# A four-layer graph network on one core: sweeps in pairs, the gates' first layer a step ahead, stored strips, and another split of the gate moves

## The chip, the cores and the metric

The kernel runs on one core of a Trainium2 chip, in one launch. The metric is the device time in microseconds (us). TensorE (PE) multiplies, VectorE (DVE), ScalarE (ACT) and GpSimd (POOL) work element by element, SyncE (SP) issues most of the DMAs; GpSimd issues the DMAs whose rows go to computed places.

## The reference

Four layers act one after the other on 6250 nodes of 64 features, over 200000 edges whose destinations are sorted. Ahead of each stands a layer norm with a relu, behind each the result is added to x.

```python
edge_index = jnp.stack([src, dst])
h = jnp.maximum(_layernorm(x, axis=-1), 0.0)
x = x + _L0_gnn_ref(h, src, dst, W1, b1, W2, b2)       # gcn, twice: segment_sum(h[src] * norm_out) * norm_in @ W + b
...
x = x + _L1_gnn_ref(h, ...)                            # attention: softmax over each node's edges, segment_sum(weights * edges)
...
x = x + _L2_gnn_ref(h, edge_index, ...)                # twice: x @ w_self + b + mean over in-edges @ w_s2d + mean over out-edges @ w_d2s
...
# L3: gated by the edges' attributes
    x_t = _mlp2(x, W1n, b1n, W2n, b2n)
    e_t = _mlp2(edge_attr, W1e, b1e, W2e, b2e)         # leaky_relu(v @ W1 + b1, 0.1) @ W2 + b2
    msgs = x_t[src] * e_t * dp_scale
    aggregated = jax.ops.segment_sum(msgs, dst, num_segments=num_nodes)
    out = x + aggregated * res_w                       # then a layer norm of its own
```

## The kernel before

**Layout.** The nodes are 49 blocks of 128 (NT = 49), 49 blocks are 7 groups of 7 (NBLK = NB = 7), the edges 196 groups of 1024. Sums over edges are matrix products with 0/1 matrices ("hot" strips, built by comparing indices with a ramp) or with the 6272 x 6272 adjacency matrix of edge counts, which is built once and kept in HBM in bf16.

**Stages.** Between two stages stands a barrier of all engines (`end_phase`). In order of time: loads; *rank* (26 strips of 8192 edges: rank of each edge within its block); *sort* (49 strips); *build* (one strip of the adjacency matrix and one of its transpose per block of 128 nodes); norms; sweeps 0 and 1 (layer 0); attention scores (*attend*) and peaks; *gather* (`l1_gather`, the attention sums); for layer 2 a node product, sweeps 2 and 3, another product, sweeps 4 and 5; *layer 3* (`l3_blocks`); output.

**The gates.** The layer-3 MLP of the edge attributes runs beside the rank (two groups per strip and pair of strips, 52 calls of 128x1024) and the sort (46 calls). A group goes through `gate_hidden` (PE, L505 and L506; the attributes come by SP's load at L497), `gate_scale` (ACT, L513: 0.1 x), `gate_bend` (DVE, L517: the maximum), `gate_out` (PE, L525 and L531) and `gate_store` (ACT, L539 and its DMA at L541). In `turn` of the rank, PE issues per strip: hidden twice, the rank products of the strip before (L611), out twice. DVE has in its queue for a strip: a comparison (L591), a scan of 4096 columns (L593, the long one), a product (L599), and the two bends; one stands behind the scan's end and one ahead of the next scan. Per strip SP loads four arrays of 512 KB and the attributes (2 x 256 KB), ScalarE stores two gates of 512 KB, and a part of the table of rows is zeroed (1 MB). Buffers of the MLP are two deep.

**The gate moves.** The gates lie in edge order in `gate_d` and are wanted by place in `gate_b`. `move_gates` (L191 to L217) does this on GpSimd in 49 rounds; a round loads 4 groups (L196), copies their indices (L204) and issues 32 indirect stores (L211), 8 per group. A round's loads wait until the stores out of the same buffers have landed. Which rounds run in which stage stands in `MOVES`: 8 in the build, 5 in each of sweeps 0 and 1, 15 in attend, 4 in each of sweeps 2 to 5. A stage doesn't end before its rounds are issued. Layer 3 begins when all have landed.

**A sweep** (`sweep_short`) multiplies the 49 blocks of h (as three bf16 pieces, L1521 and L1526) with the adjacency matrix. It has 7 turns of 7 blocks; SP loads one piece of 1568 KB per block (L1494 or the line for adj_s) into a ring of four. After each turn ACT and DVE take the sums out of PSUM, PE multiplies them by the weights (`product`, L1536 and L1539; the one of turn i - 1 behind block 1 of turn i, the last one at the end), DVE scales them, and in sweeps with a tail also does bias, norm, relu and the split into pieces (`tail_nodes`) for the next use. The second convolution of layer 0 multiplies the pieces (`other`) that the tail of the first writes; both sweeps of a layer-2 convolution multiply the same pieces.

**Gather and layer 3** both go over the 49 blocks. Each block needs a hot strip of 128 x 6400 (25 pairs of slices, `hot[J % 3]` in the gather and `hot[J % 2]` in layer 3), which DVE builds in two instructions of 3072 and 3328 columns (L2957, L3299). In layer 3 each block has 7 units (U = 7): PE gathers (L3346), DVE multiplies by the gates (L3315) and takes the remainder (L3306), GpSimd takes a further one (L3395), PE scatters with the hot strip (L3361). SP loads per unit 224 KB of gates and per block one row strip of 1568 KB.

## Time and profile before

| | us |
|---|---|
| median of 3 runs | 5998.64 (5997.0 to 6001.39) |
| the profiled execution, own time | 5995.88 |
| its span in the profile | 5994.3 |

| stretch of the profiled execution | from | to |
|---|---|---|
| rank | 113 | 597 |
| sort | 598 | 984 |
| build | 1005 | 1585 |
| sweeps 0 and 1 | 1645 | 2190 |
| attend | 2280 | 3126 |
| gather | 3197 | 3974 |
| sweeps 2 and 3 | 4057 | 4590 |
| sweeps 4 and 5 | 4626 | 5160 |
| layer 3 | 5254 | 5942 |

Over the whole span PE is busy 4534.2 us (76%), DVE 3681.7 (61%), ACT 2143.0 (36%), GpSimd 3127.3 (52%), and the DMA moves 253 GB/s in the mean. Times in the rows further down are us from the span's start. An average over the span says little here, since each stage has another limit; read a stretch by itself, then look which engine stands idle in it, and behind which name. "Idle before <- X" means that the engine stood still ahead of the instruction and that X ended last of what it waited for; "issue" means that nothing in the profile explains the time. The granted clock is TensorE's, as a share of its full speed.

### The profile page before, as it was taken

The page shows a single profiled execution, that of the slowest core. Times are in us where ns is not written, and L with a number is a line of the kernel's source. Part 1 is how long each engine was busy: PE and PEld are TensorE (multiplying, and loading weights), DVE is VectorE, ACT ScalarE, POOL GpSimd, SP SyncE. Part 2 cuts the span into 40 slices and gives each one's busy share as a digit, 9 for nine tenths or more (in the row PEclk, how much of TensorE's full clock was granted, in tenths as well). Part 3 has the DMA queues.
Part 4 walks back from the last instruction along what each step waited for, and adds up shares of the span by engine and source line. Part 5 has one row for each costly group of instructions (what it writes and reads, how often), then busy time and mean ns, then how long its engine had stood idle before and what let it go on. Part 6 is the DMA issues. An engine that isn't in the chain of part 4 may idle for free. (4 is left out here: it accounts for less than half of the span.)

```text
span 5994.3 us, 148242 instructions
## 1 busy us (share of the span) xinstructions
PE 4534.2 (76%) x58935; PEld 3127.9 (52%) x58935; DVE 3681.7 (61%) x4093; ACT 2143.0 (36%) x5695; POOL 3127.3 (52%) x2864
## 2 busy tenths in 40 slices
PE   1555776877498987988975888858898989767664
PEld 0444665666344453444435887754445445466664
DVE  5777998988611127666658999970011002299997
ACT  0222224888400007888875777740000000100000
POOL 0000002888575727777725887836371736067775
PEclk9666998999798978999997998979997999689998
DMA  5887665877498948888853555529895989366664
GB/s 146 256 254 228 222 227 216 314 309 307 174 368 301 356 165 320 329 327 317 325 197 150 208 207 205 210 86 339 302 363 203 369 301 360 110 212 233 230 230 140
DMA packets 526191, 1516.51 MB, mean 253 GB/s; under 512 B 70918, under 2 KB 382281, under 8 KB 459209
## 3 DMA queue, kind: packets, MB, share of 16 engines
q1 hardware_dynamic: 433226, 1355.76, 62.7%
q0 software_dynamic: 65856, 102.87, 5.1%
q10 hardware_dynamic: 26656, 51.39, 2.3%
q8 instruction: 340, 5.57, 0.4%
q14 instruction: 113, 0.92, 0.0%
HBM read 1084.81 MB, written 425.00 MB: 252 GB/s over the span
## 5 line engine op out<-in xcount | busy, mean ns | idle before, releaser
L211 POOL DMA_INDIRECT gate_b<-mv_rows,mv_idx x1568 | 1769.2, 1128 | 518.1 <-issue 480.4
L3150 POOL TENSOR_TENSOR g_msg<-g_msg 128x455 f32<-128x455 f32 x343 | 543.5, 1595 | 169.5 <-DVE g_msg L2992 169.5
L3117 ACT ACTIVATE g_msg<-g_psg,g_expw 128x64 f32<-128x64 f32 x2401 | 532.8, 363 | 163.7 <-PE g_psg L3063 159.1
L3395 POOL TENSOR_TENSOR q_msg<-q_msg 128x448 f32<-128x448 f32 x343 | 487.0, 1429 | 161.2 <-DVE q_msg L3306 161.2
L1575 DVE COPY high<-ps_h 128x512 f32<-128x512 f32 x42 | 29.0, 691 | 865.3 <-PE ps_l L1526 865.3
L1521 PE MATMUL ps_h<-ring,h 128*128 128x512 bf16 (+1 forms) x2058 | 432.1, 363 | 105.1 <-DMA ring<-adjT_s 83.0
L1562 ACT COPY low<-ps_l 128x448 f32<-128x448 f32 x42 | 22.3, 532 | 1364.4 <-PE ps_l L1526 1364.4
L1521 PE MATMUL ps_h<-ring,other 128*128 128x512 bf16 (+1 forms) x2058 | 431.8, 363 | 68.0 <-DMA ring<-adjT_s 46.7
L841 POOL IOTA f_spare_i<- 128x8 int32 x1 | 0.1, 134 | 915.3 <-POOLq L106 915.3
L196 POOL DMA_DIRECT2D mv_rows<-gate_d x196 | 111.9, 571 | 533.7 <-issue 440.0
L1521 PEld LDWEIGHTS ps_h<-ring,h 128*128 128x128 bf16 x2058 | 194.0, 100 | 326.5 <-issue 144.3
L1521 PEld LDWEIGHTS ps_h<-ring,other 128*128 128x128 bf16 x2058 | 194.1, 100 | 289.1 <-issue 107.5
L2992 DVE TENSOR_TENSOR g_msg<-g_msg 128x455 f32<-128x455 f32 x343 | 321.8, 959 | 22.5 <-ACT g_msg L3120 18.5
L2682 PE MATMUL b_psl<-b_work,b_wa 128*14 128x512 f32 (+1 forms) x686 | 323.9, 554 | 11.3 <-DVE b_work L2618 7.5
L981 ACT ACTIVATE m_strip<-m_ps 128x896 bf16<-128x896 f32 x343 | 309.0, 936 | 45.6 <-PE m_ps L956 45.6
L2618 DVE SCALAR_TENSOR_TENSOR b_work<-b_work,b_psz 128x512 f32<-128x512 f32 (+1 forms) x343 | 215.7, 629 | 167.1 <-ACT b_work L2730 166.7
L3063 PE MATMUL g_psg<-h,g_rows 128*128 128x64 bf16 x7203 | 292.6, 200 | 10.2 <-issue 10.2
L3306 DVE TENSOR_TENSOR q_msg<-q_msg 128x448 f32<-128x448 f32 x343 | 294.3, 858 | 0.0
L3346 PE MATMUL q_psg<-h,q_rows 128*128 128x64 bf16 x7203 | 274.2, 195 | 19.8 <-DVE q_iota L3291 19.8
L3063 PEld LDWEIGHTS g_psg<-h,g_rows 128*128 128x128 bf16 x7203 | 277.7, 103 | 12.5 <-issue 11.0
L3346 PEld LDWEIGHTS q_psg<-h,q_rows 128*128 128x128 bf16 x7203 | 261.2, 99 | 21.1 <-DVE q_iota L3291 20.0
L3384 ACT COPY q_outs<-q_pso 128x192 f32<-128x192 f32 x49 | 15.6, 318 | 695.1 <-PE q_pso L3361 695.1
(396 smaller groups left out, 10669.8 us busy)
## 6 DMA issues: line engine op xcount, KB each, us to landing
ring<-adjT_s SPq DMA_DIRECT2D x196, 1568.0 KB, 9.5
ring<-adj_s SPq DMA_DIRECT2D x98, 1568.0 KB, 9.0
adj_s<-m_strip SPq DMA_DIRECT2D x49, 1568.0 KB
adjT_s<-m_strip SPq DMA_DIRECT2D x49, 1568.0 KB
g_rows<-src_hot SPq DMA_DIRECT2D x49, 1568.0 KB, 10.9
g_rowd<-dloc_d SPq DMA_DIRECT2D x49, 1568.0 KB, 6.7
q_rows<-src_hot SPq DMA_DIRECT2D x49, 1568.0 KB, 6.6
q_gates<-gate_b SPq DMA_DIRECT2D x343, 224.0 KB, 3.2
```

Of the source, the lines that this page charges most:

```text
L211: nc.gpsimd.indirect_dma_start(gate_b, bass.IndirectOffsetOnAxis(ap=mv_idx[:, b, k:k + 1], axis=0), mv_rows[:, b, k * D:(k + 1) * D], None ...
L981: nc.scalar.activation(unit_of(j, u), rows, ACT.Copy, accum_out=part).then_inc(act_out, 1)
L1521: nc.tensor.matmul(sums(ps_h[:, bank, h], h), mine[:, k, 0:P], moving(t, h), start=k == 0, stop=k == NT - 1)
L2618: nc.vector.scalar_tensor_tensor(out=work[0:ch, b, 0:w], in0=work[0:ch, b, 0:w], scalar=0.5, in1=ps_z[0:ch, b, 0:w], op0=ALU.subtract, op1 ...
L2682: nc.tensor.matmul(ps_l[:, J % 2, 0:w], wa[:, u, :], work[:, ring(J, u), 0:w], start=u == 0, stop=u == U - 1, skip_group_check=True).then_ ...
L2992: nc.vector.tensor_tensor(msg[:, b, 1, :], msg[:, b, 0, :], upper(b, 0), ALU.subtract).then_inc(rest, 1)
L3063: mm = nc.tensor.matmul(ps_g[:, b, k * D:(k + 1) * D], rows_s[:, J % 2, n * P:(n + 1) * P], h3[:, n, part * D:(part + 1) * D], start=part ...
L3117: nc.scalar.activation(msg[:, b, 0, k * C1:k * C1 + D], ps_g[:, b, k * D:(k + 1) * D], ACT.Copy, scale=expw[:, J % 2, n:n + 1])
L3150: nc.gpsimd.tensor_tensor(msg[:, b, 2, :], msg[:, b, 1, :], upper(b, 1), ALU.subtract).then_inc(last, 1)
L3306: nc.vector.tensor_tensor(msg[:, b, 1, :], msg[:, b, 0, :], upper(b, 0), ALU.subtract).then_inc(rest, 1)
L3346: mm = nc.tensor.matmul(ps_g[:, b, k * D:(k + 1) * D], rows[:, J % 2, n * P:(n + 1) * P], h3[:, n, part * D:(part + 1) * D], start=part == ...
L3395: nc.gpsimd.tensor_tensor(msg[:, b, 2, :], msg[:, b, 1, :], upper(b, 1), ALU.subtract).then_inc(last, 1)
```

## The change

There are five parts.

1. *Rank and sort.* The first layer of a gate group (`gate_hidden` on PE, `gate_scale` on ACT) is issued one step ahead: behind the second layer of the group that had its buffer, and ahead of the rank products. The last turn is written out by itself.
2. *Moves.* The build has no rounds; sweeps 0 and 1 have 7 each in place of 5, sweeps 2 to 5 have 5 each in place of 4. Attend keeps 15.
3. *Sweeps in pairs.* `sweep` with its `sweep_short` becomes `sweep_pair` with `sweep_pair_short`: two sweeps in one block, with no barrier between them. The ring runs on from the first into the second, the weights of both are loaded ahead, and the last product of the first sweep stands behind block 1 of the second. Where the first sweep has a tail whose pieces the second multiplies (layer 0), PE waits in the second sweep's first turn for `ready`, one step of it per block. GpSimd runs the rounds of both one after the other.
4. *Gather.* The slices 15 to 24 of every hot strip (128 x 2560 in bf16, 640 KB) are stored in HBM, in `dst_hot`, from SP's queue between the row load and the load of `dst_row`. DVE waits for the store before it writes over the buffer (three strips deep).
5. *Layer 3.* DVE builds only slices 0 to 14, in one instruction of 3840 columns at unit 2; SP loads the other ten at unit 5 of the block before, after that block's predecessor has been scattered. PE's first scatter of a block also waits for the load. In the first block the load waits for five of the six pieces, and the first gate loads stand behind it.

```diff
-MOVES = {"build": (0, 8), "sweep0": (8, 13), "sweep1": (13, 18), "attend": (18, 33), "sweep2": (33, 37), "sweep3": (37, 41),
-         "sweep4": (41, 45), "sweep5": (45, 49)}
+MOVES = {"sweep0": (0, 7), "sweep1": (7, 14), "attend": (14, 29), "sweep2": (29, 34), "sweep3": (34, 39),
+         "sweep4": (39, 44), "sweep5": (44, 49)}
...
+    KEPT = 15
+    dst_hot = dram("dst_hot", (NT, P, (NT2 // GP - KEPT) * P * GP), BF16)
...
-                def turn(i, first, fresh):
+                def turn(i, first, last):
                     for b in range(2):
                         for m in range(2):
-                            n = i * 4 + (2 * b + m)
-                            gate_hidden(pe, gates, n, m, i * 32 + (16 * b + 16), first and b == 0)
-                        if not (first and b == 0):
-                            rank(i if b else i - 1, 1 - b, fresh and not (b and not first))
-                        for m in range(2):
                             gate_out(pe, gates, i * 4 + (2 * b + m), m, first and b == m == 0)
...
+                            if not (last and b == 1):
+                                gate_hidden(pe, gates, i * 4 + (2 * b + m + 2), m, i * 32 + (16 * b + 32), False)
+                        rank(i, b, first)
...
                 def _(pool):
                     nc.gpsimd.iota(iota_i[:], pattern=[[1, P], [0, GP]], base=P, channel_multiplier=0).then_inc(pl, 1)
-                    move_gates(pool, "build")
...
+                    turn(0, 0, True)
+                    for m, job in enumerate(jobs):
+                        if job.tail is not None:
+                            tail_loads(sp, tiles_of[m], job.tail)
+                    for m in range(2):
+                        with sp.Fori(1 - m, NBLK) as i:
+                            turn(m, i, False)
...
+                    def program(m):
+                        def turn(i, bank):
+                            fresh = isinstance(i, int) and i == 0
+                            for kb in range(NBLK):
+                                if m == 1 and fresh and follows:
+                                    pe.wait_ge(ready, kb + 1)
+                                swept(m, i, kb, bank)
+                                if kb == 1 and not (m == 0 and fresh):
+                                    product(*((m - 1, NBLK - 1) if fresh else (m, i - 1)))
+                        alternating(pe, m, turn)
+                    program(0)
+                    program(1)
+                    product(1, NBLK - 1)
...
+                    for m in range(2):
+                        move_gates(pool, f"sweep{n0 + m}")
...
                             row_s(i, J + 1)
+                            hot_kept(i, J + 1)
...
+                    def hot_kept(i, J):
+                        sp.wait_ge(hots, number(i, J, 1) * 2)
+                        sp.nop(nofuse=True)
+                        line = dst_hot[bass.ds(number(i, J), 1)].rearrange("a p f -> p (a f)")
+                        sp.dma_start(line, hot[J % 3][:, KEPT:NT2 // GP].rearrange("p g v k -> p (g v k)")) \
+                            .then_inc(hot_out[J % 3], 16)
...
                             dve.wait_ge(scat, chunk(i, J - 2))
+                            dve.wait_ge(hot_out[J % 3], i * 64 + 16 * (J // 3))
...
+                            if u == 5 and not final:
+                                if J > 0:
+                                    sp.wait_ge(scat, chunk(i, J))
+                                strip(i, J + 1)
...
                                 if u == 2:
-                                    spread(i, J + 1, slice(0, 12), J == 0)
-                                if u == 4:
-                                    spread(i, J + 1, slice(12, NT2 // GP), J == 0)
-                    spread(0, 0, slice(0, 12), True)
-                    spread(0, 0, slice(12, NT2 // GP), True)
+                                    spread(i, J + 1, slice(0, KEPT), J == 0)
+                    spread(0, 0, slice(0, KEPT), True)
...
                         if u == 0:
-                            pe.wait_ge(hots, i * 8 + (2 * J + 2))
+                            pe.wait_ge(hots, i * 4 + (J + 1))
+                            pe.wait_ge(hots_in[J % 2], i * 32 + (16 * (J // 2) + 16))
```

TensorE, one strip of the rank, before: `e_ps_vr` is the first layer's sum (from the attributes `e_attrr`), `e_ps_er` the second layer's, `r_ps` the rank's.

```order
L525 MATMUL e_ps_er<-e_b2,e_one 128x512 x2
L531 MATMUL e_ps_er<-e_w2,e_hidr 128x64 x16
L505 MATMUL e_ps_vr<-e_one,e_b1 128x512
L506 MATMUL e_ps_vr<-e_attrr,e_w1 128x512
L505 MATMUL e_ps_vr<-e_one,e_b1 128x512
L506 MATMUL e_ps_vr<-e_attrr,e_w1 128x512
L505 MATMUL e_ps_vr<-e_one,e_b1 128x512
L506 MATMUL e_ps_vr<-e_attrr,e_w1 128x512
L505 MATMUL e_ps_vr<-e_one,e_b1 128x512
L506 MATMUL e_ps_vr<-e_attrr,e_w1 128x512
L611 MATMUL r_ps<-halves,h3 128x2 x32
L525 MATMUL e_ps_er<-e_b2,e_one 128x512 x2
```

The same strip in the changed kernel:

```order
L527 MATMUL e_ps_er<-e_b2,e_one 128x512 x2
L533 MATMUL e_ps_er<-e_w2,e_hidr 128x64 x16
L507 MATMUL e_ps_vr<-e_one,e_b1 128x512
L508 MATMUL e_ps_vr<-e_attrr,e_w1 128x512
L507 MATMUL e_ps_vr<-e_one,e_b1 128x512
L508 MATMUL e_ps_vr<-e_attrr,e_w1 128x512
L527 MATMUL e_ps_er<-e_b2,e_one 128x512 x2
L533 MATMUL e_ps_er<-e_w2,e_hidr 128x64 x16
L507 MATMUL e_ps_vr<-e_one,e_b1 128x512
L508 MATMUL e_ps_vr<-e_attrr,e_w1 128x512
L507 MATMUL e_ps_vr<-e_one,e_b1 128x512
L508 MATMUL e_ps_vr<-e_attrr,e_w1 128x512
L613 MATMUL r_ps<-halves,h3 128x2 x32
```

The four first-layer pairs stood together behind both second layers; now two stand behind each second layer, and they belong to the next strip's groups.

GpSimd, the build, before: the round's loads into `mv_rows`, the copies of indices, the stores into `gate_b`.

```order
L899 IOTA m_iota_i 128x256
L196 DMA mv_rows<-gate_d 128x512
L204 COPY mv_idx<-gidx 128x8
L196 DMA mv_rows<-gate_d 128x512
L204 COPY mv_idx<-gidx 128x8
L196 DMA mv_rows<-gate_d 128x512
L204 COPY mv_idx<-gidx 128x8
L196 DMA mv_rows<-gate_d 128x512
L204 COPY mv_idx<-gidx 128x8
L211 DMA gate_b<-mv_rows,mv_idx 308352x64 x32
L216 UNCONDITIONAL_BRANCH
```

And in the changed kernel, from the build's start to the next stage:

```order
L905 IOTA m_iota_i 128x256
L902 UNCONDITIONAL_BRANCH
L225 UNCONDITIONAL_BRANCH
L104 ISA x2
L104 COMPARE_AND_BRANCH
L190 UNCONDITIONAL_BRANCH
L1140 UNCONDITIONAL_BRANCH
L104 UNCONDITIONAL_BRANCH
L104 ISA
L1684 UNCONDITIONAL_BRANCH
L1686 MEMSET upto 128x128
```

The rounds are gone from here; the first one (written out, since it has no buffers to wait for) now stands at the start of sweep 0.

DVE in layer 3, around the building of a hot strip, before:

```order
L3306 TENSOR_TENSOR q_msg<-q_msg 128x448
L3299 TENSOR_TENSOR q_hot<-q_iota,ids 128x3072
L3315 TENSOR_TENSOR q_msg<-q_psg,q_gates 128x448
L3306 TENSOR_TENSOR q_msg<-q_msg 128x448
L3315 TENSOR_TENSOR q_msg<-q_psg,q_gates 128x448
L3306 TENSOR_TENSOR q_msg<-q_msg 128x448
L3299 TENSOR_TENSOR q_hot<-q_iota,ids 128x3328
L3315 TENSOR_TENSOR q_msg<-q_psg,q_gates 128x448
L3306 TENSOR_TENSOR q_msg<-q_msg 128x448
```

And in the changed kernel:

```order
L3372 TENSOR_TENSOR q_msg<-q_psg,q_gates 128x448
L3363 TENSOR_TENSOR q_msg<-q_msg 128x448
L3356 TENSOR_TENSOR q_hot<-q_iota,ids 128x3840
L3372 TENSOR_TENSOR q_msg<-q_psg,q_gates 128x448
L3363 TENSOR_TENSOR q_msg<-q_msg 128x448
L3372 TENSOR_TENSOR q_msg<-q_psg,q_gates 128x448
L3363 TENSOR_TENSOR q_msg<-q_msg 128x448
L3372 TENSOR_TENSOR q_msg<-q_psg,q_gates 128x448
L3363 TENSOR_TENSOR q_msg<-q_msg 128x448
```

One comparison of 3840 columns stands at unit 2, and none at unit 4.

## Rows read from the trace of the kernel before

**Rows 1.** Stretches: length, then busy us of each engine, TensorE's granted clock, DMA share.
```profile
113.00:597.00 484.00, 277.78 (x2912) 205.18 (x2912) 381.78 (x156) 112.42 (x152) 0.00 (x0) 0.66 0.86 248
598.00:984.00 386.00, 289.75 (x4192) 241.64 (x4192) 346.01 (x342) 105.32 (x141) 0.00 (x0) 0.91 0.61 228
1005.00:1585.00 580.00, 445.85 (x7203) 363.00 (x7203) 494.54 (x248) 481.20 (x882) 491.02 (x321) 0.94 0.78 302
...
1914.00:2190.00 276.00, 245.88 (x1666) 124.70 (x1666) 50.02 (x105) 5.18 (x14) 171.49 (x200) 0.93 0.90 324
...
3197.00:3974.00 777.00, 640.05 (x14406) 607.23 (x14406) 729.98 (x884) 576.26 (x2891) 597.05 (x441) 0.90 0.55 205
4057.00:4318.00 261.00, 240.91 (x1666) 123.21 (x1666) 17.28 (x35) 3.72 (x7) 135.84 (x160) 0.96 0.93 334
...
5254.00:5942.00 688.00, 479.85 (x9604) 448.00 (x9604) 627.90 (x786) 15.60 (x49) 532.83 (x441) 0.96 0.64 223
```

**Rows 2.** DVE's groups in the rank: count, busy, mean ns, idle before, releasers.
```profile
L517 DVE TENSOR_TENSOR e_hidr<-e_ps_vr,e_hidr 128x1024 f32<-128x1024 f32 x52 | 63.6, 1224 | 91.6 <-ACT e_hidr L513 91.6
```

**Rows 3.** Stretches inside two strips of the rank, columns as in rows 1.
```profile
303.79:311.30 7.51, 2.38 (x47) 2.19 (x44) 7.51 (x2) 1.86 (x4) 0.00 (x0) 0.89 0.99 365
311.30:314.30 3.00, 0.36 (x2) 0.32 (x4) 2.97 (x4) 0.00 (x0) 0.00 (x0) 0.50 0.03 10
314.30:322.22 7.92, 7.62 (x78) 5.39 (x74) 4.20 (x3) 3.15 (x5) 0.00 (x0) 0.65 1.02 232
322.22:330.30 8.08, 2.12 (x34) 1.96 (x34) 8.08 (x2) 1.16 (x3) 0.00 (x0) 0.77 0.99 355
...
332.30:340.77 8.47, 8.39 (x60) 5.46 (x61) 4.65 (x5) 2.25 (x3) 0.00 (x0) 0.53 1.03 225
```

**Rows 4.** DVE's groups in the sort stage, columns as in rows 2.
```profile
L517 DVE TENSOR_TENSOR e_hids<-e_ps_vs,e_hids 128x1024 f32<-128x1024 f32 x46 | 56.2, 1222 | 27.0 <-ACT e_hids L513 26.4
```

**Rows 5.** GpSimd's timeline, build's end: start, us, operation, idle before.
```profile
1583.75 0.96 POOL L211 DMA_INDIRECT gate_b<-mv_rows,mv_idx  x1 [0.30 <-issue]
1595.18 0.21 POOL L1650 MEMSET upto<- 128x128 f32 x1 [10.46 <-POOLq L106]
```

**Rows 6.** The stretch behind the build's last stores, columns as in rows 1.
```profile
1581.00:1585.00 4.00, 0.00 (x0) 0.00 (x0) 0.00 (x0) 0.00 (x0) 2.90 (x3) 0.50 0.07 25
```

**Rows 7.** GpSimd's timeline in the first two sweeps: starts of rounds, last store.
```profile
1645.45 0.60 POOL L196 DMA_DIRECT2D mv_rows<-gate_d  x1 [49.57 <-issue]
...
1690.01 0.59 POOL L196 DMA_DIRECT2D mv_rows<-gate_d  x1
...
1915.31 0.59 POOL L196 DMA_DIRECT2D mv_rows<-gate_d  x1 [33.29 <-issue]
...
2150.03 0.97 POOL L211 DMA_INDIRECT gate_b<-mv_rows,mv_idx  x1 [0.30 <-issue]
```

**Rows 8.** GpSimd's indirect stores: in the first two sweeps, then in the build.
```profile
L211 POOL DMA_INDIRECT gate_b<-mv_rows,mv_idx x320 | 312.9, 978 | 110.2 <-issue 97.5 <-DMA mv_rows<-gate_d 11.3 <-POOL mv_idx L204 0.7
...
L211 POOL DMA_INDIRECT gate_b<-mv_rows,mv_idx x256 | 435.3, 1701 | 79.9 <-issue 78.2 <-DMA mv_rows<-gate_d 1.2 <-DMA gate_b<-mv_rows,mv_idx 0.3
```

**Rows 9.** DVE's timeline at the end of the second sweep.
```profile
2188.45 0.62 DVE L1234 TENSOR_TENSOR h_all<-h_all,tl_rstd 128x448 f32<-128x448 f32 x1
```

**Rows 10.** TensorE's timeline between the third and the fourth sweep.
```profile
4310.50 0.43 PE L1536 MATMUL ps_y<-w,high 128*128 128x64 f32 x2 [1.25 <-DVE high L1576]
...
4311.13 0.43 PE L1536 MATMUL ps_y<-w,high 128*128 128x64 f32 x2
...
4331.82 5.39 PE L1521 MATMUL ps_h<-ring,h 128*128 128x512 bf16 x14 [15.91 <-DMA ring<-adj_s]
```

**Rows 11.** DVE's groups in layer 3, by shape.
```profile
L3315 DVE TENSOR_TENSOR q_msg<-q_psg,q_gates 128x448 f32<-128x448 f32 x343 | 210.5, 614 | 55.0 <-PE q_psg L3346 47.6 <-DMA q_gates<-gate_b 7.0
L3299 DVE TENSOR_TENSOR t_all<-q_iota,ids 128x3328 bf16<-128x3328 bf16 x25 | 47.0, 1879 | 0.0
...
L3299 DVE TENSOR_TENSOR t_all<-q_iota,ids 128x3072 bf16<-128x3072 bf16 x25 | 43.7, 1748 | 0.0
```

More of the change, by code:

```diff
@@ L636, in take, with turn @@
                     copy.then_inc(taken, 1)
-                def turn(i, first, seconds):
+                def turn(i, first, last, seconds):
                     for b in range(2):
-                        for m in range(2):
-                            gate_scale(act, gates, i * 4 + (2 * b + m), m, first and b == 0)
-                        if not (first and b == 0):
-                            take(i if b else i - 1, 1 - b, seconds[b])
                         for m in range(2):
@@ L744, in sort, with turn @@
                     mm.then_inc(sorted_s, 1)
-                def turn(i, first, with_gates=True):
+                def turn(i, first, with_gates=True, last=False):
                     for b in range(2):
-                        if with_gates:
-                            gate_hidden(pe, gates, i * 2 + b, b, i * 16 + 16, first)
+                        if with_gates and not (last and b == 1):
+                            gate_hidden(pe, gates, i * 2 + (b + 1), 1 - b, i * 16 + (16 + 16 * b), first and b == 0)
                         sort(i, b, first)
@@ L752, in turn @@
                             gate_out(pe, gates, i * 2 + b, b, first and b == 0)
+                gate_hidden(pe, gates, 0, 0, 16, True)
                 turn(0, True)
-                with pe.Fori(1, PAIRS) as i:
+                with pe.Fori(1, PAIRS - 1) as i:
                     turn(i, False)
+                turn(PAIRS - 1, False, last=True)
                 for i in range(PAIRS, NT // 2):
@@ L765, in take, with turn @@
                                    ps_s[:, b, 0:2 * NT].rearrange("p (a k) -> p a k", a=2)).then_inc(taken, 1)
-                def turn(i, first, with_gates=True):
+                def turn(i, first, with_gates=True, last=False):
                     for b in range(2):
-                        if with_gates:
-                            gate_scale(act, gates, i * 2 + b, b, first)
+                        if with_gates and not (last and b == 1):
+                            gate_scale(act, gates, i * 2 + (b + 1), 1 - b, first and b == 0)
                         take(i, b)
@@ L1598, in _ @@
-                    if tail is not None:
-                        s = Steps(dve, t.chain)
-                        tail_bias(dve, t, tail, s)
-                    every(dve, turn)
+                            s = Steps(dve, t.chain)
+                            tail_bias(dve, t, tail, s)
+                        every(dve, m, turn)
+                    program(0)
+                    program(1)
                 @block.gpsimd
                 def _(pool):
-                    move_gates(pool, f"sweep{n}")
+                    for m in range(2):
+                        move_gates(pool, f"sweep{n0 + m}")
@@ L2884, in l1_gather @@
             rowd_in = sem("g_rowd_in")
+            hot_out = [sem(f"g_hot_out{b}") for b in range(3)]
             def upper(b, part):
```

235 lines of the change are left out of this document (128 added, 107 removed).

## The prediction, made before the changed kernel was run

> **What bounds the kernel now.** The kernel is a chain of stages with a barrier between any two, so I read it by stage: first the table of stretches, to see in each which engine or the DMA is nearly full; then, where none is, the groups of instructions with what ended the idle time before them; then the timelines at the seams. In the rank stage nothing is full: DVE is busy 382 of 484 us, the DMA at 0.86, TensorE at 278 with a granted clock of 0.66 [rows 1]; DVE's idle time is 91.6 us ahead of 52 instructions, all ended by ScalarE's L513 [rows 2]. In the sort DVE is busy 346 of 386 us and loses 26.4 to the same line [rows 1, 4]. In the sweeps TensorE is busy 246 of 276 or 241 of 261 us beside a DMA share of 0.90 to 0.93, and between two sweeps it stands for 15.9 us [rows 1, 10]. In the gather and in layer 3 DVE is full (730 of 777, 628 of 688) [rows 1]. GpSimd does not end a sweep: its last round of gate moves there ends at 2151 [rows 7] and the second sweep at 2189 [rows 9].
>
> **Rank: minus 60.** Strips start every 18.5 us (the windows of rows 3 are cut where a strip's scan starts, at 303.79, 322.22 and 340.77). PE now runs the first layer of a group behind the second layer of the group before, so its bend finds L513 long done: what is taken away is at most the 91.6 us, 3.5 per strip, and DVE's own work is 381.78 / 26 = 14.7 us. The next thing late is the DMA. In the strip that begins at 303.79 it was at 0.99 for 7.51 us, at 0.03 for 3.00 and at 1.02 for 7.92, so 15.6 us of full DMA; in the next 8.0 + 0.0 + 8.7 = 16.8, nearly nothing in the 2 us left out [rows 3]. The hole of 2 to 3 us in each is where everything waits for the scan; it closes, and the strip falls to the DMA's mean, 16.2, or a little less since shares over 1 cannot be whole: 16.1. That is 2.36 x 25 = 59, with the first strip's share 60. Bounds: 88 if DVE sets the pace (91.6 x 25/26), and 46 if a strip loses only 1.8 us, the hole not quite closed. The attribute load of the next strip stands behind the row loads in SP's queue, and the first layer now needs it earlier; that is a rival below. TensorE was busy 2.4 + 0.4 + 7.6 = 10.4 us of the first of these strips [rows 3], so it is not next.
>
> **Sort: minus 25.** 26.4 us ahead of 46 bends [rows 4], the DMA at 0.61 and TensorE at 290 of 386 [rows 1]: nothing is ready to take their place but the last group's wait. Bounds -27 and -15.
>
> **Build: minus 4.** The building's pace is ScalarE's (481 of 580 [rows 1]), and the moves ride beside it. The last move starts at 1583.75 [rows 5], and the stage's stores have left the DMA by 1581, behind which its share is 0.07 [rows 6]. So the stage's end comes 1 to 4 us sooner, and a few blocks that the moves' DMA had lengthened give 1 or 2 more; bounds -14 (if the whole 10.5 us of idle time behind the last move [rows 5] are the moves' own) and 0. If those 10.5 us do belong to them, the same stands at the new last round, ahead of the barrier of the first pair, and the two cancel.
>
> **First pair of sweeps: plus 117.** This is the step on which the sign could hang. Ten rounds become fourteen. A round is 4 loads, 4 copies and 32 indirect stores; each store is 0.97 us with 0.30 idle ahead of it [rows 7], so 32 x 1.27 = 40.6 is a floor. The first round of a sweep, which finds its buffers empty, takes 1690.01 - 1645.45 = 44.6. The five of the second sweep run from 1915.31 to 2151.0, 235.7 us; less 44.6, the other four take 47.8 each [rows 7]. After the change nothing stops GpSimd at the seam. Without it the two sweeps would end near 2165 (2189 less the seam). GpSimd: 44.6 + 10 x 47.8 + 3 x 46 (an estimate between the two, for those with no sweep beside them) = 660.6 from 1645.45, so 2306. The stage ends at 2189.07 now [rows 9]: +117. The floor, 14 x 40.6 = 569, would give 2214, +25, but no round here was at it; fourteen like the first give 2270, +81. Above: 14 x 48.5 = 679 is +135, with the 10.5 at the end +145. I keep +95 to +130 for my own case.
>
> **Second and third pair: minus 21 each.** The seam: the last matrix product of a sweep ends 1.25 us before 4310.50 and the next sweep begins at 4331.82 [rows 10]: 22.6 us. The last product (seven tiles, 0.63 from one to the next [rows 10], 4.4 us) stays on TensorE, behind the second block of the next sweep. What goes is the barrier, the weights' load and the first ring load. The first block took 5.39 us at the low clock, where a block at the full clock is about 2.8; +2.6. So 22.6 - 4.4 + 2.6 = 20.8. In a sweep the DMA is at 0.93 beside a TensorE of 241 in 261 [rows 1], so a ring that runs on fills the seam but doesn't run much ahead: bounds -24 and -12. GpSimd has 10 rounds here, 44.6 + 9 x 47.8 = 475 from 4057, which ends at 4532, ahead of the pair's new end (4590 - 21). It is close enough to name (36 us of room), not to price.
>
> **Gather: plus 1.** One store of 640 KB per block. DVE is the bound and the DMA at 0.55 with 205 GB/s [rows 1]: 15.9 us per block hold 3.25 MB, with 0.66 MB more it is 10.5 us of full DMA. The new wait is DVE's, for the store of three blocks ago, and the store sits in SP's queue between two row loads that are issued a block ahead. Bounds -1 and +6.
>
> **Layer 3: minus 68.** Per block DVE builds the hot strip in two instructions, 1.748 and 1.879 us [rows 11], 3.63 in all. The 256 elements between them cost 0.131 us, so 3840 elements cost 1.879 + 512 x 0.00051 = 2.14. Saved: 3.63 - 2.14 = 1.49 per block, x 48 = 71.5; I take 68, since a block in which DVE waits for TensorE anyway gives less, and the first strip costs a little once. What is late next: DVE idles 47.6 us for TensorE and 7.0 for gates [rows 11], and TensorE is busy 480 of 688; a block is 14.0 us, with the DMA at 0.64 of it 9.0 us for 3.1 MB (223 GB/s [rows 1]); 0.66 MB more make 10.9, under the new 12.6. The strip's load waits for the scatter of the block before and has most of a block to land. Bounds: -85 (a hot instruction also blocks GpSimd's additions, whose 533 us are 10.9 per block) and -50 (the wait for TensorE grows by a third of what is saved).
>
> **Sum.** -60 - 25 - 4 + 117 - 21 - 21 + 1 - 68 = -81. The profiled execution took 5995.9 us, so 5915; it lies 2.8 under the median of the runs (5998.6), so I predict 5918.
>
> **Weighed against the Trainium skill.** The page "DMA: Bandwidth & Descriptors", section Specifications, gives some 358 GB/s from HBM per core. The first window of rows 3 moved 365 GB/s at a share of 0.99, the last 232 at 1.02. By the page's figure the strip's bytes (2.7 + 0.03 + 1.8 MB in those windows) need 12.8 us, an estimate, the DMA is no bound, and the rank would give 88; by the row's share it is one. "SBUF — State Buffer", section "SBUF: two separate sides", says that GpSimd can't write the descriptors of its own DMAs while DVE is in one of its two-port modes. That speaks for taking the rounds from the build, and the trace agrees so far: 1701 ns a store there, 978 in the first two sweeps [rows 8]. It speaks against the fourteen rounds only if the pair's DVE work blocks as the build's does.
>
> **Rivals.**
> 1. *The rank is bound by DVE, not by the DMA.* For: in the windows with a share over 1 only 232 GB/s moved, so the share may count waiting. Against: the hole is all the DMA has free. It gives 28 more: 5890.
> 2. *Layer 3 gives half.* The strip's load pushes the gates' loads back on SP's queue and DVE waits for gates at the start of each block, 0.7 us x 48 = 34: 5952.
> 3. *The first layer ahead gains nothing.* The attribute load stands behind 2 MB of rows, and the bend waits for it as it did for L513; the rank's 60 stay: 5978. For: the DMA is full when it is issued. Against: attributes have a ring of their own, a strip deep.
> 4. *Slower: GpSimd's rounds stretch.* Stores in the build take 1.70 us and 0.31 of idle time [rows 8], so a round there is 32 x 2.01 + 7 = 71 us. In the pair they would have to rise from 47.8 to 47.8 + 81 / 13 = 54 us each to eat the gain. At 57 it is 5918 + 13 x 9.2 = 6038. For: the tails' DVE work and all the ring's transfers lie beside them, as in the build. Against: the rounds in just this company took 47.8, and DVE is busy only 50 of 276 us [rows 1].
> 5. *GpSimd doesn't bind.* Its rounds run near the floor once nothing competes: the pair ends at 2214, 92 sooner: 5826.
>
> **Chances.** Forecast 0.55, rival 1 0.17, rival 2 0.10, rival 3 0.05, rival 4 0.05, rival 5 0.03, anything else 0.05, half of it slow. The forecast's own range, from the bounds added as independent, is 5893 to 5945. Rivals 1 and 2 are in the range, the far ends of 3, 4 and 5 out: 5875 to 5963. About 0.2% (12 us) is what a measurement of this kernel can tell from no change; faster 0.90, same 0.04, slower 0.06.
>
> **What would show it.** Right: strips of the rank 16.1 us apart with no hole in the DMA's share and DVE's idle time ended by the DMA or TensorE; a stretch after 2165 in which only GpSimd works, until about 2306; one pair's seam with no pause over 2 us on TensorE; layer-3 blocks of 12.6 us. Wrong: rounds of over 50 or under 46 us; strips at 14.9 or at 18.4; a DVE wait for gates or for the scatter's matmuls over 1 us per block in layer 3; a pause of the ring at 2 or more blocks behind a seam. What would turn the sign is the length of the rounds alone.

## The result, and the profile after

| | us |
|---|---|
| before, median of 3 runs | 5998.6 (5997.0 to 6001.4) |
| changed kernel, median of 3 runs | 5938.2 (5927.8 to 5953.6) |
| ratio | 0.9894, 95% interval 0.9865 to 0.9924 |
| profiled execution of the changed kernel, own time; span | 5953.6; 5951.9 |

The change makes the kernel 60 us faster; I had said 81. The time is in the range (5875 to 5963) and between the forecast (5918) and rival 2. The executions of the changed kernel lie 26 us apart, and the profiled one is the longest of the three, so the stages below are read against its own gain of 42 us and not against 60.

The stages of the changed kernel, as stretches (length, then busy us of PE, PEld, DVE, ACT and GpSimd, granted clock, DMA share, GB/s); those of before are rows 1:

```profile
114.00:513.00 399.00, 279.31 (x2912) 203.81 (x2912) 381.71 (x156) 111.41 (x153) 0.00 (x0) 0.64 1.00 300
515.00:870.00 355.00, 270.41 (x4192) 223.98 (x4192) 343.18 (x342) 105.68 (x141) 0.00 (x0) 0.97 0.66 248
888.00:1465.00 577.00, 448.20 (x7203) 369.29 (x7203) 494.07 (x248) 482.28 (x882) 0.77 (x1) 0.93 0.66 272
1535.00:2031.00 496.00, 480.31 (x3290) 243.59 (x3290) 89.41 (x175) 8.38 (x20) 356.27 (x411) 0.98 0.99 359
2031.00:2170.00 139.00, 5.40 (x42) 4.14 (x42) 7.03 (x15) 0.55 (x2) 105.43 (x124) 0.51 0.14 46
2257.00:3163.00 906.00, 767.12 (x9799) 368.32 (x9800) 565.94 (x939) 758.59 (x1424) 588.17 (x602) 0.94 0.80 298
3236.00:4013.00 777.00, 640.64 (x14406) 607.75 (x14406) 730.68 (x885) 578.71 (x2891) 598.08 (x442) 0.90 0.68 247
4107.00:4602.00 495.00, 476.03 (x3262) 243.61 (x3290) 57.44 (x109) 6.92 (x13) 333.04 (x386) 0.98 0.98 354
4663.00:5162.00 499.00, 481.99 (x3262) 246.18 (x3290) 64.54 (x134) 8.34 (x20) 333.81 (x387) 0.96 0.97 351
5253.00:5902.00 649.00, 473.04 (x9604) 442.34 (x9604) 587.43 (x741) 15.64 (x49) 481.37 (x441) 0.96 0.83 292
```

and, of before, attend, which rows 1 left out:

```profile
2250.00:3126.00 876.00, 755.36 (x9800) 364.29 (x9800) 563.65 (x940) 758.79 (x1425) 589.24 (x602) 0.97 0.82 309
```

The same by stage, from the first to the last product of TensorE or to the next stage's first operation, one profiled execution each (the last column is what the working of the prediction gave):

| stage | before | after | difference | predicted |
|---|---|---|---|---|
| rank and sort, with the places behind them | 889.1 | 774.4 | -114.7 | -85 |
| build | 592.2 | 586.8 | -5.4 | -4 |
| norms and first pair | 595.2 | 722.4 | +127.2 | +117 |
| attend | 837.9 | 868.5 | +30.6 | 0 |
| gather | 768.8 | 768.7 | -0.1 | +1 |
| second pair | 509.1 | 494.8 | -14.3 | -21 |
| third pair | 506.6 | 497.9 | -8.7 | -21 |
| layer 3 | 685.1 | 627.7 | -57.4 | -68 |
| all the rest | 610.3 | 610.7 | +0.4 | 0 |

Three things are to be seen. The rank went down further than I had said, to 399 us, with a DMA share of 1.00. Between 2031 and 2170 hardly anything works but GpSimd (105 us busy of 139, DVE 7, TensorE 5): this is the forecast stretch. And attend, which the change doesn't touch, lost 31 us at a granted clock of 0.94 instead of 0.97.

The first pair, on GpSimd's timeline (start, us, operation) and then TensorE's, where the stage ends:

```profile
1529.23 0.76 POOL L198 DMA_DIRECT2D mv_rows<-gate_d  x1 [53.45 <-issue]
```

```profile
2191.49 0.97 POOL L213 DMA_INDIRECT gate_b<-mv_rows,mv_idx  x1 [0.30 <-issue]
```

```profile
2197.44 1.67 PE L1818 MATMUL ps_xn<-ident,h_all 128*64 128x128 f32 x7 [159.95 <-PEq L106]
```

From 1529.23 to 2192.46 the fourteen rounds take 663.2 us; the working had 660.6. The three rounds with no sweep beside them took 44.4 to 45.7 us each, the others 46.9 to 49.0.

The rank, as rows 2 and 3 had it (DVE's bends; then two stretches of 15 us):

```profile
L519 DVE TENSOR_TENSOR e_hidr<-e_ps_vr,e_hidr 128x1024 f32<-128x1024 f32 x52 | 63.7, 1225 | 7.0 <-ACT e_hidr L515 4.4
```

```profile
303.00:318.00 15.00, 8.48 (x54) 5.37 (x52) 14.81 (x7) 3.05 (x3) 0.00 (x0) 0.55 1.04 312
318.00:333.00 15.00, 10.92 (x167) 8.50 (x166) 14.42 (x7) 5.52 (x9) 0.00 (x0) 0.77 1.03 308
```

The 91.6 us of rows 2 are 7.0. DVE is busy 14.4 to 14.8 of each 15 us: a strip now takes 14.9 or 15.3 us.

Layer 3, DVE's groups (those of before are rows 11, without this one of before: the remainders):

```profile
L3306 DVE TENSOR_TENSOR q_msg<-q_msg 128x448 f32<-128x448 f32 x343 | 294.3, 858 | 0.0
```

```profile
L3363 DVE TENSOR_TENSOR q_msg<-q_msg 128x448 f32<-128x448 f32 x343 | 305.8, 892 | 0.0
L3372 DVE TENSOR_TENSOR q_msg<-q_psg,q_gates 128x448 f32<-128x448 f32 x343 | 210.9, 615 | 56.6 <-PE q_psg L3400 50.4 <-DMA q_gates<-gate_b 5.8
L3356 DVE TENSOR_TENSOR t_all<-q_iota,ids 128x3840 bf16<-128x3840 bf16 x25 | 53.7, 2149 | 0.0
```

The new comparison takes 2.149 us (estimated 2.14). The remainders, 858 ns each before, take 892, and 343 x 0.034 = 12 us of the gain are gone by that. Not each of them is longer: in the trace 54 and 57 of the 343 take 0.62 us, but 106 took 1.10 us before and 151 do now.

### The profile page after: what moved, and what is told of

Same layout as the page of the kernel before. It is cut to its first block and busy times, and to the rows that moved or that the text cites. A ratio compares the mean times of both kernels' runs of the same rounds, so it can differ in the third digit from the quotient of the medians.

```text
span 5951.9 us, 148515 instructions
## 1 busy us (share of the span) xinstructions
PE 4517.1 (76%) x58879; PEld 3115.7 (52%) x58935; DVE 3624.8 (61%) x4044; ACT 2146.3 (36%) x5695; POOL 2863.3 (48%) x2864
## 5 line engine op out<-in xcount | busy, mean ns | idle before, releaser
L213 POOL DMA_INDIRECT gate_b<-mv_rows,mv_idx x1568 | 1586.7, 1012 | 522.4 <-issue 476.3
L3450 POOL TENSOR_TENSOR q_msg<-q_msg 128x448 f32<-128x448 f32 x343 | 435.3, 1279 | 157.4 <-DVE q_msg L3363 157.4
```

The source lines that it names most:

```text
L213: nc.gpsimd.indirect_dma_start(gate_b, bass.IndirectOffsetOnAxis(ap=mv_idx[:, b, k:k + 1], axis=0), mv_rows[:, b, k * D:(k + 1) * D], None ...
L3450: nc.gpsimd.tensor_tensor(msg[:, b, 2, :], msg[:, b, 1, :], upper(b, 1), ALU.subtract).then_inc(last, 1)
```

## The experiments

Twelve kernels were run, in three groups. The kernel before ran beside each group, with medians of 6001.7 (e1 to e4), 6005.5 (e5 to e8) and 5992.7 us (e9 to e12); a ratio is against those. The stage times in this section are from one profiled execution of each kernel, from the same marks as the table above. Such an execution can lie off the median: the profiled one of e3 took 5986.5 us, 17 more than its median, that of e4 12 more, those of e1 and e2 10 and 13 less. So stages are compared with stages, and their sum is not the difference of the medians.

| kernel | median us | ratio, 95% interval | rank and sort | first pair with norms | attend | 2nd, 3rd pair | layer 3 |
|---|---|---|---|---|---|---|---|
| before | 5998.6 | | 889.1 | 595.2 | 837.9 | 509.1, 506.6 | 685.1 |
| changed | 5938.2 | 0.9894 (0.9865 to 0.9924) | 774.4 | 722.4 | 868.5 | 494.8, 497.9 | 627.7 |
| e1, old split of moves | 5792.9 | 0.9657 (0.9641 to 0.9673) | 774.2 | 568.6 | 868.1 | 485.9, 491.4 | 626.4 |
| e2, gates alone | 5910.6 | 0.9855 (0.9838 to 0.9871) | 774.9 | 591.3 | 867.0 | 507.3, 509.2 | 679.3 |
| e3, pairs alone | 5969.9 | 0.9947 (0.9929 to 0.9965) | 893.0 | 576.9 | 864.6 | 496.7, 495.7 | 680.9 |
| e4, strips alone | 5942.1 | 0.9901 (0.9883 to 0.9918) | 893.1 | 592.5 | 839.2 | 510.8, 513.6 | 628.2 |
| e8, moves 8, 4+4, 17, 4 x 4 | 5797.1 | 0.9655 (0.9628 to 0.9682) | 775.0 | 566.8 | 868.3 | 491.4, 486.9 | 628.2 |
| e9, e1 and 512 KB more per strip | 5849.9 | 0.9769 (0.9742 to 0.9797) | 812.6 | 571.9 | 868.6 | 499.9, 484.8 | 627.9 |
| e10, e1 with KEPT = 10 | 5793.7 | 0.9672 (0.9646 to 0.9698) | 773.4 | 574.4 | 867.7 | 495.7, 489.5 | 614.9 |
| e11, e1 shifted by 64 instructions | 5868.2 | 0.9784 (0.9760 to 0.9807) | 776.4 | 567.1 | 832.8 | 496.2, 496.5 | 730.0 |
| e12, e1 shifted by 128 | 5764.7 | 0.9623 (0.9603 to 0.9642) | 774.5 | 567.4 | 833.4 | 491.2, 487.5 | 627.7 |

**e1: the moves back where they were.**

```diff
-MOVES = {"sweep0": (0, 7), "sweep1": (7, 14), "attend": (14, 29), "sweep2": (29, 34), "sweep3": (34, 39),
-         "sweep4": (39, 44), "sweep5": (44, 49)}
+MOVES = {"build": (0, 8), "sweep0": (8, 13), "sweep1": (13, 18), "attend": (18, 33), "sweep2": (33, 37), "sweep3": (37, 41),
+         "sweep4": (41, 45), "sweep5": (45, 49)}
```

> The changed kernel with the old split of the gate moves (8 rounds in the build, 5 and 5 in the first pair, 15 in attend, 4 in each later sweep). Theory: the first pair is bound by GpSimd's fourteen rounds; with ten (44.6 + 9 x 47.8 = 475 us) TensorE ends it, so from its first product to attend's first product it takes 570 us in place of 722, and the build is about 4 us longer. That puts the whole near 5938 - 152 + 4 = 5790. Rival: the pair is bound by its DMA (share 0.99) rather than by the rounds; then it gets only the work in which GpSimd was alone, less some 20 us, and the whole is near 5830. A rival on the build: the rounds cost it nothing or up to 10 us, by the idle time behind its last move. On attend, which was 31 us longer in the changed kernel than before with the same number of rounds: if the rounds' order (which groups are moved there) did it, it is back at 874; if where its code lies, it may be anything between 874 and 906.

Measured 5792.9 us. The first pair with the norms takes 568.6 us in place of 722.4, the build 591.4 in place of 586.8. Both are the theory's sizes (152 and 4), and the rival by which the DMA held the pair falls. So moving the rounds cost 154 us in the first pair for 5 in the build. The end of the build is still there: in the changed kernel, where GpSimd has nothing to do in it, 11 us lie between the last product (1464.0) and the next stage (1475.1), so the 10.5 us of rows 5 were not the moves' own. Attend stays at 868.

**e2, e3 and e4: one part each.**

```diff
 e2: only the hunks of the rank's and the sort's turn
 e3: only sweep_pair and its calls, with the old MOVES
 e4: only dst_hot, hot_kept, strip and the shorter spread
```

> The kernel before with only the gates' first layer a step ahead, in the rank and in the sort. Theory: strips of the rank are then bound by DVE's own work, 14.9 to 15.3 us each in place of 18.46, minus 85; the sort minus 30; so near 5999 - 115 = 5884, and every later stage as before. Rival, as I had predicted: the DMA binds at 16.1 us a strip, minus 60, and the whole is near 5913. In the changed kernel's one profile the rank took 399 us, which speaks for the first.

> The kernel before with only the sweeps in pairs. Theory: each seam of 22 to 27 us closes, and part comes back since the ring's loads now never rest and the DMA (share 0.97 to 0.99) is late at some blocks. With 8 rounds of moves in a later pair in place of 10 less comes back than in the changed kernel (where the pairs gained 14 and 9): 16 to 20 each, the first pair 22. Whole: minus 55 to 60, near 5941. Rival: what comes back belongs to the lost pauses alone and not to the moves; then the later pairs gain 14 and 9 as there, and the whole is near 5953. A wider rival: attend shifts by up to 30 us with the place of its code.

> The kernel before with only the strips stored in the attention sums and loaded in layer 3. Theory: layer 3 is 55 us shorter (its longer remainders on DVE included), the gather within 1 us of before, so near 5999 - 55 = 5944. Rival, my first sum: 68 shorter, and the 13 us that are missing in the changed kernel came from something outside this part; then 5931.

e2: rank and sort give 114 us, as in the changed kernel, and the first theory holds; but the whole gains only 91, since attend is 29 us longer. e3: the pairs give 18 (with the norms), 12 and 11, the whole 32 where I expected 55 to 60: the later pairs are near the rival's numbers (14 and 9), and attend took 27. e4: layer 3 gives 57 and the whole 60; attend is as before. So the parts add up by stage, and 27 to 30 us of attend come with e2 and with e3, which share no line, and not with e4. Both alter the length of the engines' code ahead of attend; e4 alters it behind.

What happens in attend is seen at a turn of its loop. Of before (TensorE: start, us, operation, idle before):

```profile
2602.50 0.84 PE L2666 MATMUL b_psz<-b_rows,b_own 128*64 128x512 bf16 x6 [2.83 <-issue]
2603.17 1.34 PE L2672 MATMUL b_psz<-b_rows,h 128*64 128x128 bf16 x24
```

and of the changed kernel:

```profile
2614.89 1.17 PE L2700 MATMUL b_psz<-b_rows,b_own 128*64 128x512 bf16 x6 [2.82 <-issue]
2615.84 0.54 PE L2706 MATMUL b_psz<-b_rows,h 128*64 128x128 bf16 x6
2620.88 1.17 PE L2706 MATMUL b_psz<-b_rows,h 128*64 128x128 bf16 x18 [4.49 <-issue]
```

Both wait 2.8 us behind the jump. The changed kernel waits 4.5 us more, ended by nothing that the profile shows, in the middle of a run of equal products, twelve products behind the jump; this comes at six of the loop's turns, 3.9 to 5.5 us each, and from 2507 to 2517, around the first of them, the granted clock is 0.54, nearly the low level of 1.2 GHz (it is 1.00 in the 10 us behind). A turn takes some 109 us in place of 104.

e2 has the same second pause; e3 has not. There ScalarE stops instead, twice at each of six turns, for 4.3 to 5.2 us and then for 3.7 to 4.2; the profile puts most of the first ones down to TensorE, the second ones to "issue". Waits over these turns (us in total, times, longest), TensorE in e2 and ScalarE in e3:

```profile
PE b_psz L2676 <- issue: 28.7, 6, 5.8
```

```profile
ACT b_work L2760 <- issue: 23.7, 6, 4.1
```

So the 29 and the 27 us are one kind of wait on two engines. The trace also says what is waited for. In every pause just named the instruction queue lands a packet, of 16,384 bytes for TensorE and 8,192 for ScalarE, and the engine goes on 1.3 to 1.7 us behind the landing: in the changed kernel's turn one lands at 2613.20, ahead of the products at 2614.89, and one at 2619.50, ahead of those at 2620.88. These are waits for code.

**e5 to e8: idle instructions, and another split.** e5 and e6 are the changed kernel with 64 and 256 idle instructions of TensorE in a branch that is never run; e7 is e1 with 64; e8 is e7 with the rounds split anew.

```diff
-                idle(block, "scalar", "tensor")
+                idle(block, "scalar")
+                block.tensor(lambda pe: [pe.nop(nofuse=True) for _ in range(65)])
```

> The changed kernel with 64 idle instructions more on TensorE in a branch that is never run (the build's wide form), so that all of TensorE's code behind it lies 64 instructions further on and nothing else is changed. Theory: attend's 30 us more come from where its code lies: at each turn of its loop TensorE stands a second time, 3.9 to 5.5 us some 24 instructions behind the jump, waiting for code. With the loop's start 64 further on that place is 216 behind or so, and the second wait shrinks or goes: attend's products take 838 to 845 us in place of 868, the whole near 5938 - 25 to 30 = 5910. Rival: attend is longer for a reason of its own in the changed program (the other groups that GpSimd moves beside it, a colder start behind GpSimd's lone stretch); then it stays at 868. That the same 865 to 868 us stood in three kernels that change nothing in attend speaks for the first.

> The same with 256 idle instructions. Theory: if code comes in pieces of 16.4 KB (5.70 MB in 348 packets of the instruction queue) and an instruction takes 64 bytes, a shift by 256 puts the loop on the same place within a piece, and attend is as slow as without: 866 to 870 us, the whole 5938. Rival: any shift, or only luck of the one place, gives the 838 back, or the place matters in another period; then it lies elsewhere.

> The changed kernel with the old split of the gate moves and the 64 idle instructions of the run before last. The two are independent, so near 5793 - 28 = 5765; if attend's length is no matter of place, 5793.

> As the run before, with the rounds split 8 in the build, 4 and 4 in the first pair, 17 in attend and 4 in each later sweep. Theory: within the first pair the moves' traffic makes the ring late at some blocks, so with 8 rounds in place of 10 it gains 2 to 4 us, and attend has room for 17 (15 ended 125 us before it did), at no cost: near 5762. Rival: the two more rounds cost attend as much, since its own DMA share is 0.90 beside them: 5765 to 5770.

Measured 5937.3 (0.9896, 0.9877 to 0.9916), 5944.9 (0.9908, 0.9888 to 0.9928), 5795.9 (0.9655, 0.9638 to 0.9672) and 5797.1 us. Attend takes 869.3, 864.4, 866.8 and 868.3 us, with the pause at the same instruction in e5 and e6. e5, e7 and e8 missed what the theory said of it; e6 goes with both readings. Either place doesn't matter, or these idle instructions don't lie in the code; the four runs can't tell that. (With the real instructions of e11 below, the first falls. The second is likely, since the pause didn't move by one product, but no run shows it.) e8 answers one thing beside it: its two rounds less in the first pair and two more in attend change next to nothing (566.8 for the pair with the norms, against 568.6 in e1; attend 868.3 against 866.8 in e7). The DMA share of 0.90 that its expectation gives attend is 0.80 in the changed kernel's row above.

**e11 and e12: real instructions.** e1 with 32 or 64 transposes (64 or 128 instructions) in the wide form's branch, which never runs.

```diff
                 def _(pe):
...
+                    for _ in range(32):
+                        nc.tensor.transpose(ps[0][:], rows[:, 0:P], ident[:])
                     turn(0, True)
```

> The same base with 32 transposes (64 instructions of TensorE) in a branch that is never run, the wide form's, ahead of attend's code. The idle instructions of the two runs before changed nothing at all, not even where the second pause in a turn stands, so they may have been dropped. Theory: place matters, the pause moves by 64 instructions or goes, attend's products take 838 to 860 us in place of 867, the whole is 5765 to 5790. Rival: attend's pause doesn't hang on the place of the code within TensorE's stream; 867 again and the pause 24 instructions behind the jump.

> The same with 64 transposes, 128 instructions. Theory: the pause moves by 128 instructions; what it costs depends on how much of the code ahead of it was there in time, 838 to 860 us for attend's products. Rival: 867 with the pause at the same place.

Now attend takes 832.8 and 833.4 us, 35 less than in e1, and its second pause is gone. A turn of e12:

```profile
2459.06 1.49 PE L2704 MATMUL b_psz<-b_rows,b_own 128*64 128x512 bf16 x6 [2.95 <-DVE b_work L2656]
2460.34 1.50 PE L2710 MATMUL b_psz<-b_rows,h 128*64 128x128 bf16 x24
```

(The 2.95 us are the wait behind the jump again; the profile puts it down to DVE, but a packet of code lands in it, at 2457.39.) So the place of the code is the cause: nothing that is executed was altered. e12 is the fastest kernel of the study, 5764.7 us. And e11 shows the other side, which no theory of mine had: layer 3 takes 730 us in place of 626. One of its turns (TensorE, in e11):

```profile
5216.97 0.76 PE L3404 MATMUL q_psg<-h,q_rows 128*128 128x64 bf16 x11 [4.11 <-issue]
5220.82 0.69 PE L3404 MATMUL q_psg<-h,q_rows 128*128 128x64 bf16 x10 [3.08 <-issue]
```

Two waits for code in a row, 4.1 and 3.1 us, at every fourth block, which is one turn of that loop; these blocks take 20 to 22 us, most of the others 12.6. The packets of TensorE's code in the whole run (number, MB, share), in e11 and then in e12:

```profile
q8 instruction: 440, 7.21, 0.5%
```

```profile
q8 instruction: 341, 5.59, 0.4%
```

The 99 more all lie in layer 3, nine for each of eleven turns of its loop: e12 loads that loop's code once (8 packets in the stage) and then has none to wait for, e11 loads it anew at each turn (107 packets). The whole lies 103 us above e12 by a shift of 64 instructions that never run.

**e9: more bytes in the rank.**

```diff
+                def extra(i, b):
+                    line = same_d.rearrange("(a n) -> a n", a=1)
+                    sp.dma_start(more[0:D, b, :], line[:, bass.ds((i * 2 + b) * CE, CE)].to_broadcast([D, CE])).then_inc(more_in[b], 16)
...
                         zero(sp, zero_gate, (i * 2 + b) * ZW)
+                        sp.wait_ge(more_in[b], i * 16 + 16)
+                        extra(i, b)
```

> The changed kernel with the old split of the gate moves (5793 us) and one load of 512 KB more per strip of the rank, into a buffer that nobody reads (27 or 28 loads, 11% more bytes than a strip's 4.7 MB). In the changed kernel the rank's DMA share reads 1.00 while DVE never waits for a load. Theory A: a share of 1.00 still has room, as the 300 GB/s beside it say; the strips stay at 14.9 to 15.3 us, and the whole within 5 us of 5793. Theory B, that of my prediction: the share is what is full; then strips become 11% longer, 16.6 us, the rank 40 us longer, the whole near 5833.

Measured 5849.9 us, 57 more than e1; rank and sort are 38.4 longer. The rank's stretch in e1 and in e9, and in e9 the waits of the gates' chain (waited for, us in total, times, longest):

```profile
114.00:513.00 399.00, 266.95 (x2912) 195.26 (x2912) 381.82 (x156) 111.01 (x153) 0.00 (x0) 0.66 1.00 300
```

```profile
114.00:555.00 441.00, 276.44 (x2912) 202.91 (x2912) 382.25 (x157) 111.16 (x153) 0.00 (x0) 0.63 1.00 306
```

```profile
PE e_ps_vr L507 <- DMA e_attrr<-in_attr_dram: 214.8, 26, 59.4
...
DVE e_hidr L519 <- ACT e_hidr L515: 45.4, 23, 3.3
```

Theory B holds for the stage: with 11% more bytes the strips take 16.7 us in the mean, and DVE waits 45 us for a first layer whose attributes land late. The share reads 1.00 in both, at 300 and 306 GB/s. But it does not hold in every strip. e9 up to and behind 433 us:

```profile
133.00:433.00 300.00, 190.72 (x2014) 140.74 (x2010) 256.81 (x104) 76.82 (x105) 0.00 (x0) 0.62 1.03 308
433.00:541.00 108.00, 71.74 (x766) 52.30 (x768) 102.17 (x43) 28.98 (x41) 0.00 (x0) 0.64 1.02 339
```

In the first stretch the strips' scans start 17.1 us apart, in the second 15.6, with the same bytes per strip and the same share. So for most of the stage DVE and the DMA bind at nearly the same 15 us, but a share of 1 is no fixed number of bytes, and what lets 339 GB/s pass in the last strips isn't shown. Nor does the run separate the bytes from their order: the added load also stands in SP's queue, behind a wait for the one of two strips before. The other 19 us of the 57 I can't place: in the profiled executions the build is 7 us longer and the second pair 14, the third 7 shorter.

**e10: more of the strip from HBM.**

```diff
-    KEPT = 15
+    KEPT = 10
```

> The same base with 15 of the 25 slices stored and loaded (960 KB per block) and 10 built by DVE (2560 columns). DVE saves 1280 x 0.00051 = 0.65 us per block, 31 us in all. If the remainders on DVE grow again as GpSimd's share of the time beside them grows (they grew by 34 ns each in the changed kernel, 12 us), 25 remain, near 5768. Rival: the DMA, at a share of 0.83 in layer 3 with 10 slices, is late with gates or strips at 15 (10.6 + 1.1 = 11.7 us of a block of 12.1), and nothing or less than 10 us is gained. In the gather the store grows to 960 KB at a share of 0.68: 0 to 3 us.

Measured 5793.7 us, no different from e1 (5792.9). Layer 3 gives 11.5 us where 25 to 31 were expected, just over the rival's 10; in the profiled executions the first two pairs are 6 and 10 us longer than in e1, which no part of the edit explains. DVE's group in e1, then in e10:

```profile
L3374 DVE TENSOR_TENSOR q_msg<-q_psg,q_gates 128x448 f32<-128x448 f32 x338 | 207.5, 614 | 51.6 <-PE q_psg L3402 48.5 <-DMA q_gates<-gate_b 2.8
```

```profile
L3374 DVE TENSOR_TENSOR q_msg<-q_psg,q_gates 128x448 f32<-128x448 f32 x332 | 204.3, 615 | 71.0 <-PE q_psg L3402 37.6 <-DMA q_gates<-gate_b 30.3 <-PE q_pso L3418 2.9
L3358 DVE TENSOR_TENSOR t_all<-q_iota,ids 128x2560 bf16<-128x2560 bf16 x25 | 37.0, 1482 | 0.0
```

The comparison fell to 1.482 us as expected, but the wait for gates rose from 2.8 to 30.3 us: at a DMA share of 0.89 the gates stand behind the strips' loads.

## Why the prediction was right, and where it was not

The total came in the range and on the right side; its size was 81 for 60. That it is so near is in good part luck: terms that missed by 30 us one way and 40 the other cancelled, beside 31 us in a stage that the working left out.

**Rank.** The step that failed is that the strip falls "to the DMA's mean", 16.1 us: strips take 14.9 to 15.3 and the rank gave 85, close to rival 1's number (88). I had added up shares of busy time, 15.6 and 16.8 us, as if they were fixed work. In the changed kernel the same bytes pass in 15.1 us at a share of 1.00. Rival 1's reason was not the whole either: in e9 11% more bytes slow most of the strips, so the DMA has little room beyond this pace.

**Build** minus 5 for minus 4, **gather** 0 for plus 1: held. e1 confirms the build's; the bound of 14 us (the idle time being the moves') fell. **Sort** gave 30 for 25, outside its bounds (15 to 27). The wait of 26.4 us ahead of the bends is gone, all of it, as the mechanism said; where the other 4 us come from stays open.

**First pair.** The mechanism and the fourteen rounds held (663 us for 661), with rival 5 excluded and rival 4 too: no round took over 49, and a store took 983 ns in the mean where it had taken 978, so the port rule of the Trainium skill's page "SBUF — State Buffer" did not come to bear in this stage. The stage was 10 us longer than said, still within the +95 to +130: 3 in the rounds, 4 since TensorE's next product comes 5.0 us behind GpSimd's last store where it came 1.2 behind DVE, and 4 ahead of the first round, by the marks of the stages.

**Second and third pair.** The seam closed as said: in the first pair the first two blocks behind it waited 0.46 and 1.42 us for the ring. But I had priced each of the later pairs at 21 and the least that one gives at 12; one gave 14, the other 9, which is outside. A pause of the ring at two blocks behind a seam, one of the signs of being wrong, was there. A block far from any seam of the changed kernel's second pair:

```profile
4289.93 2.39 PE L1539 MATMUL ps_h<-ring,h 128*128 128x512 bf16 x9 [2.51 <-DMA ring<-adjT_s]
```

With the pauses gone the DMA's share is 0.98 where it had been 0.93 and less at the seam [rows 1], and TensorE waits 1.1 to 2.5 us at seven blocks of the pair. The mis-sized term is the assumption that a ring which has no reserve loses nothing in the turns behind. With eight rounds in place of ten (e1, e3 and e7 to e12) a later pair takes 484.8 to 499.9 us, where the changed kernel's take 494.8 and 497.9, so the moves' share in this is a few us.

**Layer 3** minus 57 for minus 68. The comparison was sized right, within 0.01 us. What failed is "what is late next": not TensorE (47.6 to 50.4 us of waiting) nor gates (7.0 to 5.8), but the remainders, 34 ns longer in the mean, 12 us. In the trace 45 more of them take 1.10 us in place of some 0.82, which is all of the 12 us; those of 1.10 us lie beside an addition of GpSimd for some 0.6 of their time, and such additions cover 0.57 of the remainders' time where they covered 0.55. That points at GpSimd's additions as the cause, but no run tried it. Rival 2 fell in the changed kernel and came true in e10, with more bytes.

**Attend**, 31 us, stood in no step and no rival. The working took it as untouched because no line of it is: a term put at nothing without a reason. The changed kernel has the second pause of e2, and e11 and e12 show that where its code lies is enough. Without it the profiled gain is 42 + 31 = 73, near the 81; the terms' misses of 25 and 5 to the good in rank and sort, and 10, 19 and 11 to the bad, cancel nearly.

**Rivals.** 1 happened as to its place and price, 2 in e10 alone, 3 did not (91.6 us of idle time became 7.0), 4 and 5 not. By e1 the four other parts are worth 209 us together (6001.7 to 5792.9), and the new split of the moves took 145 of them back (5792.9 to 5938.2).

## What to carry to other kernels

When work is moved from under one stage to under another, count first which engine it runs on and how long that engine is free there: eight rounds under the build cost 5 us, four of them under the first pair cost 154. When a pause between two loops is removed, price what the loads had caught up in it. And before a stage that no line touches is taken as constant, look at its loop turns in the new profile; a shift of never-executed code moved two stages here by 35 and 104 us, so versions are to be compared stage by stage, and the number of packets on the instruction queue (341 and 440 here) shows at once whether a loop's code is loaded anew.

## What the runs showed of the hardware

TensorE's waits for code at a loop's turn hang on where the code lies: 2.8 us alone or 2.8 and 4.5 in attend, none or 4.1 and 3.1 in layer 3, with the low clock behind a pause in attend. ScalarE has such waits too, 3.7 to 4.2 us at a turn of e3's attend. They are seen in the trace as "issue", with a packet of the instruction queue that lands 1.3 to 1.8 us before the engine goes on. Idle instructions in a dead branch changed nothing (e5 and e6 have the changed kernel's 348 packets), transposes there did. A DMA share of 1.00 stood for 300 GB/s in the rank; ahead of the change the two halves of a strip showed 365 GB/s at 0.99 and 232 at 1.02 [rows 3], and e9 308 at 1.03 and 339 at 1.02, so a share doesn't tell how many bytes would pass. The Trainium skill's HBM limit of 358 GB/s ("DMA: Bandwidth & Descriptors", Specifications) was not what held the rank, which moved 300 GB/s in the changed kernel and 306 in e9; the first pair's sweeps, at 359 and a share of 0.99, are at that figure.
